# Sigmoid attention: the store of a batch's normalised rows is issued between the stacks of queries 0 and keys 1

### What does this kernel compute?

```python
def _L1_xattn_ref(q, k, v, Wq, Wk, Wv, gq, bq, gk, bk, Wp, bp):   # 16 heads, head size 16
    qh = (q @ Wq.T).reshape(B, Lq, H, D).transpose(0, 2, 1, 3)
    kh = (k @ Wk.T).reshape(B, Lk, H, D).transpose(0, 2, 1, 3)
    vh = (v @ Wv.T).reshape(B, Lk, H, D).transpose(0, 2, 1, 3)
    qh = _layernorm(qh, gq, bq) * scale
    kh = _layernorm(kh, gk, bk)
    attn = jax.nn.sigmoid(jnp.einsum('bhqd,bhkd->bhqk', qh, kh))
    x = jnp.einsum('bhqk,bhkd->bhqd', attn, vh)
    return x.transpose(0, 2, 1, 3).reshape(B, Lq, C) @ Wp.T + bp

x = x + _L0_ffn_ref(_layernorm(x, axis=-1), ...)
x = x + _L1_xattn_ref(_layernorm(x, axis=-1), ctx_1024, ctx_1024, ...)
x = x + _L1_ffn_ref(_layernorm(x, axis=-1), ...)      # each token goes to its two best experts
```

### What does the change do?

In a batch that is neither the first nor the last, SyncE issued the two stores of the finished batch's rows as soon as VectorE had written them, ahead of the four stacks. Now it issues them between the second stack (queries 0) and the third (keys 1). What the stores wait for, and who waits for them, is as it was; the stores in the last batch and behind it are where they were.

```diff
@@ -1725,8 +1725,9 @@
                         operands.fetch_context(sp, io, b + 2)
                     if not first:
                         sp.wait_ge(score_ready, b * 64)
-                        rows_to_dram(b - 1)
                     for k in range(4):
+                        if k == 2 and not first:
+                            rows_to_dram(b - 1)
                         stack(b + 1, 1 - par, k)
                 else:
                     rows_to_dram(b - 1)
```

### What does the profiler show before the change?

How to read it: one execution, slowest core, us unless ns; L and a number is a source line. 1 busy time by engine, 2 the same in 40 slices (tenths; PEclk the granted TensorE clock), 3 DMA queues, 4 the chain that set the end, 5 groups by cost and what they waited for, 6 DMA issues and landing times. The chain is left out here.

```text
span 1635.5 us, 20334 instructions
## 1 busy us (share of the span) xinstructions
PE 1436.1 (88%) x6938; PEld 684.1 (42%) x6938; DVE 902.9 (55%) x2129; ACT 800.4 (49%) x1458; POOL 466.6 (29%) x464
## 2 busy tenths in 40 slices
PE   3998999999899989999899999999981199999994
PEld 1222333323233324555333433343331177777773
DVE  2877787787778754545144434443526632332194
ACT  1365556565555662333587768776760021222250
POOL 3213032130303013235032123113201125555564
PEclk8799999999999999999999999999995599999997
DMA  8646062552607122116175477446615014454552
GB/s 143 138 66 86 24 90 55 68 70 43 86 23 88 25 62 73 52 52 100 29 91 77 75 87 102 74 78 78 99 31 184 23 25 117 138 145 130 143 171 76
DMA packets 130826, 135.64 MB, mean 83 GB/s; under 512 B 20574, under 2 KB 118246, under 8 KB 130726
## 3 DMA queue, kind: packets, MB, share of 16 engines
q1 hardware_dynamic: 121798, 120.33, 40.3%
q0 software_dynamic: 7920, 13.12, 3.7%
q10 hardware_dynamic: 1008, 0.92, 0.2%
HBM read 54.61 MB, written 24.64 MB: 48 GB/s over the span
## 5 line engine op out<-in xcount | busy, mean ns | idle before, releaser
L354 ACT ACTIVATE arena<-a_score 128x512 f32<-128x512 f32 x512 | 280.1, 597 | 193.2 <-PE a_score L765 192.3
L543 DVE TENSOR_REDUCE a_neg_max<-a_max 128x1 f32<-128x512 f32 x512 | 324.4, 682 | 87.2 <-PE a_max L744 84.8
L1774 ACT ACTIVATE c_probs<-c_score 128x512 f32<-128x512 f32 x512 | 268.2, 619 | 49.5 <-PE c_score L2061 48.7
L744 PE MATMUL a_max<-k_stack,q_stack 97*128 97x512 bf16 x512 | 205.1, 403 | 29.3 <-DMA q_stack<-a_parts 15.1
L765 PE MATMUL a_score<-q_stack,k_stack 100*128 100x512 bf16 x512 | 199.6, 393 | 16.8 <-DMA q_stack<-a_neg_rows 11.3
L2061 PE MATMUL c_score<-q_stack,k_stack 96*128 96x512 bf16 x512 | 153.9, 384 | 10.7 <-DMA k_stack<-c_parts 4.9
L2906 PE MATMUL e_ps_y<-d_w,e_hT 128*128 128x256 f32 x640 | 143.9, 386 | 4.6 <-DVE e_y L2785 3.7
L2659 ACT ACTIVATE e_hT<-e_ps_h,d_b 128x640 f32<-128x640 f32 x64 | 50.8, 793 | 192.0 <-PE e_ps_h L2891 192.0
L779 PE MATMUL a_pv<-arena,a_v_ones 128*32 128x512 f32 x1024 | 142.1, 629 | 0.2 <-ACT a_sums L335 0.2
L2891 PE MATMUL e_ps_h<-e_xT,d_w 128*128 128x320 f32 x512 | 141.3, 437 | 0.5 <-ACT e_xT L2652 0.5
L2075 PE MATMUL c_pv<-c_probs,arena 128*32 128x512 f32 x1024 | 138.0, 611 | 0.0
(11 more groups left out here) (420 smaller groups left out, 1984.7 us busy)
## 6 DMA issues: line engine op xcount, KB each, us to landing
d_w<-mw SPq DMA_DIRECT2D x16, 1024.0 KB, 8.9
k_stack<-a_parts SPq DMA_DIRECT2D x96, 128.0 KB, 4.5
q_stack<-a_parts SPq DMA_DIRECT2D x96, 128.0 KB, 6.5
k_stack<-c_parts SPq DMA_DIRECT2D x84, 128.0 KB, 6.1
q_stack<-c_parts SPq DMA_DIRECT2D x84, 128.0 KB, 7.5
q_stack<-fw SPq DMA_DIRECT2D x16, 512.0 KB, 3.9
a_ctxT<-ctxT SPq DMA_DIRECT2D x8, 512.0 KB, 3.7
a_values<-a_sums SPq DMA_DIRECT2D x128, 32.0 KB, 2.0
```

The costliest lines, as they stand in the source:

```text
L354: nc.scalar.activation(probs[:, kc, hh, :], ps_score[hh % 2][:], ACT.Exp, scale=SCALE).then_inc(probs_ready, 1)
L543: nc.vector.tensor_reduce(neg_max[:, (v // HG) % 2, s, v % HG:v % HG + 1], ps_max[(4 * v + s) % MX_RING][:], AX.X, ALU.max, negate=True).t ...
L744: nc.tensor.matmul(ps_max[(4 * v + s) % MX_RING][:], q_stack[par][0:K_MAX, v, s * P:(s + 1) * P], k_stack[par][0:K_MAX, v, :], start=True, ...
L1774: nc.scalar.activation(probs[:, kc, hh, :], ps_score[hh][:], ACT.Sigmoid, scale=SCALE).then_inc(probs_ready, 1)
```

### What were the times without the change?

| what | value |
|---|---|
| time, median of 3 runs | 1644.17 us (1636.02 to 1651.01) |
| the profiled execution | 1637.29 us, span 1635.5 us |
| mean granted TensorE clock | 0.945 |
| TensorE matmul busy in the span | 1436.1 us (88%) |
| VectorE, ScalarE, GpSimd busy | 902.9, 800.4, 466.6 us |
| scores of this attention | first at 790.2 us, last at 1218.7 us |
| stores of the rows, issued | first at 867.2 us, last at 1232.2 us |

### Did it help?

Change in run time: -0.48%.

The changed kernel takes 1637.82 us (median of 22 runs, 1628.99 to 1648.70), the kernel before 1648.04 us (22 runs, 1636.02 to 1653.49). The ratio is 0.9952, with a 95% interval of 0.9933 to 0.9971: faster by half a per cent, about 8 us (the medians are 10.2 us apart, the means 8.3 us).

The account below looks back on a forecast made before the run. TensorE was taken as busy nearly all the time, held at batch starts by the new stacks' landing. Adding 0 to 0.5 us on each of six batches, 1 us in all, gave 1645 us, between 1634 and 1661.

Parts of the forecast that it names:

- the push on keys 1 and queries 1: Moved stores delay the batch's last two stacks by about 3.5 to 8 us; needed over 20 us later, so no cost.
- strongest rival: At batch start, stores share engines with queries 0, landing 3.5 us later: six times, 21 us, about 1667 us; slower chance 0.11.
- TensorE's waits for that landing: At batch starts, TensorE's scores wait for queries 0 to land: 4.9 us in all, in three batches.
- The stores in their old place: Ahead of the stacks, two 512 KB copies take some 4 us with no other transfer running; removing them there gains nothing.
- The queue kept them behind: After the change, stores start at about 944.7 us behind the last issue of queries 0, in a full queue.
- The tile of the rows was free in time: Stores land near 957 us, before xn is overwritten at 960.15 us: 3 us to spare, at 125 GB/s none.

### Why was the prediction wrong?

**The main cause.** The kernel is faster by about 8 us (ratio 0.9952) because the stack of queries 0, on whose landing TensorE waits at the start of every batch, lands sooner. (For each batch SyncE copies four stacks, with six transfers each: keys 0, queries 0, keys 1, queries 1.) It lands 15.16 us behind the first issue for keys 0 instead of 15.90 us, in the mean of five batches of one execution each. Before, it had been crowded by the stack of keys 1 behind it, which is not needed for another eight steps; the 1 MB of stores now stands between the two. With the stores left where they were and keys 1 merely held back until queries 0 had landed, that time was 15.13 us and the kernel took 1636.75 us, ratio 0.9942. With the stores moved but cut to 16 KB each, it was 15.72 us, and nothing was gained (ratio 1.0022, interval 0.9995 to 1.0049). With 1 MB of stores that nobody needs in the gap, and the stores of the rows left where they were, it was 15.19 us, and the ratio 0.9967.

**The sum.** In the profiled executions the attention is 7.3 us shorter. Queries 0 lands 0.74 us sooner on average in five batches (3.7 us) and 0.63 us sooner in the sixth (15.23 to 14.60 us), 4.3 us in all. The two batches before in which TensorE waited 2.04 and 2.06 us were 57.6 us long instead of 55.0; 1.0 us of those 2.6 is the late landing, and the remaining 1.6 us, twice, is 3.2 us, in which TensorE's clock had fallen (0.66 in the 5 us behind one of these waits). 4.3 and 3.2 make 7.5 us. TensorE's waits at the batch starts say the same: 9.1 us before, 5.1 us after, 4.0 us less. The share of the clock is that of this one pair of executions: falls of the clock also come at other places, in some executions and not in others, and how large the share is in the 8 us of the 22 runs was not measured.

**The step that failed** is the one that put the push on keys 1 and queries 1 at nothing. The prediction said that nothing is removed, asked only what the stores would delay in their new place, found that it was keys 1 and queries 1, that both had over 20 us to spare, and let that delay count neither as a cost nor as a gain. It did not ask what keys 1 had been doing to the transfer in front of it as long as it was not delayed. It was worth 0.74 us a batch for queries 0 and, where TensorE's wait fell from 2 us to under 1 us, 1.6 us of clock. The reason to ask stood in the profile of before: 24 copies that moved at 110 to 140 GB/s without a pause, keys 1 issued from 946.4 us on, queries 0 down at 953.4 us, 7 us later, and TensorE waiting for that. The prediction even named sharing as its strongest rival, with the stores as the one that would take from queries 0, and did not see that keys 1 already took from it. So it forecast 1 us more where 8 us less was measured. It also took TensorE's waits for that landing at 4.9 us in three batches, the ones that the view puts down to the stacks; with four more of about 1 us, put down to "issue", they were 9.1 us in seven.

**What held.** The stores in their old place had delayed nothing: taking them away from there brought nothing, as the kernel with the stores moved but cut to 16 KB shows. The queue kept them behind nearly all of queries 0: issued at 953.44 us, they moved in a burst of 368 and 383 GB/s from 959.6 us on, and queries 0 landed at 960.7 us. Keys 1 and queries 1 came later and nobody waited, though the push was smaller than the 3.5 to 8 us forecast: in the five batches a copy of keys 1 took 9.2 to 10.4 us from issue to landing, in the median, instead of 8.1 to 8.6 us, and one of queries 1 9.1 to 10.3 us instead of 7.0 to 8.6 us. The waits that the scores still have at batch starts are at most 1.1 us each and end with queries 0. The tile of the rows was free in time; landing 8.5 and 9.3 us behind their issue, the stores were out by 963.4 us, and it was overwritten at 967.5 us. And the mechanism of the strongest way to slower exists, one place further forward: with the stores one place sooner, ahead of queries 0, the kernel was 18 us slower; queries 0 landed 1.4 us later than before in the mean, not 3.5 us, and the fallen clock behind waits of 2.6 to 3.2 us did part of the rest.

**The order in the queue.** Keys 1, issued behind queries 0, took 0.3 us of 15.5 us from it in the ordinary batch. By the Trainium skill, in "DMA: Bandwidth & Descriptors", section "Queues, rings and completion order", the descriptors of a ring (one queue on one DMA engine) are taken up in order, but those that carry data have no barrier between them, so a later one may finish its write before an earlier one. The trace agrees as far as it shows transfers overlapping: the slice of the changed kernel from 959.6 to 961.0 us already has the 368 GB/s of the stores, though queries 0 came down only at 960.7 us; the order of single writes it does not show. The stores that now follow cost queries 0 nothing that can be seen: 15.16 us with them behind it, 15.13 us with nothing behind it. Why copies into the stacks crowd and stores to DRAM do not was not tried.

**What stays open.** Two of five batches of the kernel before, and one of five with the small stores, had a landing about 1 us later than the others; none of the fifteen batches in the three faster kernels had one. Whether that tail is caused by keys 1 behind, as its absence suggests, or merely made visible by it, the few profiled batches do not settle. Why 1 MB of stores ahead of queries 0 put it off by 1.4 to 1.8 us and not by the 3 us that they take to move stays open too.

### What carries over to other kernels?

Where a wait ends with a transfer in a full queue, look at what was issued behind that transfer as well as at what was issued ahead of it, and hold back or put last whatever is needed latest. A store that nobody waits for can serve as the spacer; one place too early, in front of the transfer that is waited for, it cost 1.1% here instead of giving 0.5%. And a wait of TensorE is dearer than its length when the clock falls behind it: 1.0 us of late landing made a batch 2.6 us longer.

### What did the runs show of the hardware that was not expected?

Six copies issued behind a stack of six (128 KB each, all of them within SBUF) put off its landing by about 0.3 us in the ordinary batch (15.50 against 15.16 us), while stores of 1 MB to DRAM issued in the same place did not. The stores move at 368 to 383 GB/s where the stacks move at 110 to 140 GB/s, so 1 MB of stores takes the queue for about 3 us and 768 KB of stack for about 6.

TensorE's clock also fell to half without a wait for a stack. In the kernel with 1 MB of unneeded stores in the gap, stretches of 5 us (columns: length, busy time of matmuls, weight loads, VectorE, ScalarE and GpSimd, granted clock, DMA share, GB/s):

```profile
1095.00:1100.00 5.00, 4.98 (x31) 1.80 (x29) 4.04 (x5) 4.99 (x12) 0.00 (x0) 1.00 0.00 0
1100.00:1105.00 5.00, 4.54 (x29) 2.49 (x29) 3.32 (x7) 2.66 (x6) 0.00 (x0) 0.78 0.00 0
1105.00:1110.00 5.00, 5.00 (x21) 0.56 (x13) 2.94 (x6) 2.31 (x5) 2.64 (x3) 0.50 0.70 107
1110.00:1115.00 5.00, 5.00 (x18) 0.65 (x15) 2.09 (x4) 2.17 (x4) 2.28 (x3) 0.50 1.16 116
1115.00:1120.00 5.00, 5.00 (x16) 0.92 (x17) 1.69 (x3) 2.28 (x5) 2.00 (x2) 0.52 1.13 140
```

TensorE was busy for 4.54 of the 5 us in which the clock fell, it stayed at 0.50 (1.2 GHz) for some 15 us, and that batch took 59.8 us where the ones ahead of it took 54.4 to 55.7 us. The same place of the batch, some 5 us ahead of the next stack of keys 0, has the same 4.54 us of busy time in all kernels. In the one trace of each, the clock fell there in all six later batches of the kernel with unneeded stores, in three of the kernel that held keys 1 back, in one of the kernel with the small stores and one of that with the stores one stack sooner, and in none of the kernel before or the changed one. What decides it was not found. These falls work against the gain and not for it: both kernels that have most of them are faster than before in the median. They are one reason why single spans of these kernels cannot be compared at half a per cent.
